# Banded attention: sums in extra value columns, GpSimd subtracting the maxima, and another order

### Which function is being tuned?

```python
def _L0_attn_b_ref(x, Wq, Wk, Wv, Wo, slopes):      # x is layernormed, (8, 512, 128)
    q, k, v = (einsum('bsd,od->bso', x, W).reshape(B, S, 16, 8) for W in (Wq, Wk, Wv))
    scores = einsum('bqhd,bkhd->bhqk', q, k) / sqrt(8)
    scores = scores + slopes[None, :, None, None] * rel[None, None]
    scores = where(abs(pos[:, None] - pos[None, :]) <= 16, scores, -inf)
    out = einsum('bhqk,bkhd->bqhd', softmax(scores), v).reshape(B, S, D)
    return einsum('bsd,od->bso', out, Wo)
```

### Which lines change?

The values get four more columns per block (36 instead of 32), filled with the head masks, so that the product yields the row sums beside the outputs. The transposed weights are now the stationary operand and the values the moving one, so the outputs lie by query and not by column; four TensorE transposes and a ScalarE copy bring them back before the output projection. The reciprocal is taken of 128x32 sums per half. GpSimd adds the negative maxima to the scores, 1024 columns at a time, and ScalarE exponentiates 1024 columns in one instruction without a bias. VectorE, ScalarE, GpSimd and TensorE get another order inside a step.

```diff
 def windowed_values(b, half_):          # TensorE
-    for n in half_spots(half_):
-        ...
-            mm(out_bank[32 * g:32 * (g + 1), lo:hi], vbd[b % 2][:, n * QUAD + g, :, :]..., weights[:, g, at_:at_ + hi - lo], ...)
-    for k in range(2):
-        for g in range(QUAD):
-            last = mm(sum_bank[32 * g:32 * (g + 1), half_ * S // 2:(half_ + 1) * S // 2], head_sum..., span[...], ...)
+    for t in range(2):
+        for g in range(QUAD):
+            for k in range(2):
+                for i in range(QUAD):
+                    n = HALF * half_ + QUAD * t + i
+                    last = mm(bank[4 + half_][32 * i:32 * (i + 1), (QUAD * t + g) * VB:(QUAD * t + g + 1) * VB],
+                              ptb[b % 2][:, g, KW * n + QB * k:KW * n + QB * (k + 1)], vbd[b % 2][:, (n + k) * QUAD + g, :],
+                              start=(k == 0), stop=(k == 1))
+def outputs_to_width(b):                # TensorE, after windowed_scores(b + 1, 1)
+    pe.wait_ge(wo_out, 2 * (b + 1))
+    to_width(tokens(on), bank[4]).then_inc(ot_full, 1)
 ...
+def below_maxima(b, half_):             # GpSimd
+    n = 2 * b + half_
+    for pair in range(2):
+        pool.wait_ge(w_max, 2 * n + pair + 1)
+        ...
+        nc.gpsimd.tensor_tensor(scores, scores, over_, ALU.add).then_inc(w_below, 1)
 def exponentials(b, half_, pair):       # ScalarE
-    for g in (2 * pair, 2 * pair + 1):
-        for i in range(HALF):
-            last = nc.scalar.activation(scores, scores, ACT.Exp, bias=nmb[:, n % 2, g * HALF + i:g * HALF + i + 1])
+    act.wait_ge(w_below, 2 * n + pair + 1)
+    scores = sc[n % 2][:, 2 * pair:2 * pair + 2, :].rearrange("p g s -> p (g s)")
+    nc.scalar.activation(scores, scores, ACT.Exp).then_inc(w_exp, 1)
 ...
-    nc.vector.reciprocal(den, bank[5][:, :]).then_inc(wo_rcp, 1)
-    nc.vector.tensor_tensor(ot, den, bank[4][:, :], ALU.mult).then_inc(wo_out, 1)
+def weighted(b, half_):                 # VectorE, once for each half
+    nc.vector.reciprocal(rcp_, both[:, :, QUAD * DB:VB]).then_inc(wo_rcp, 1)
+    nc.vector.tensor_tensor(on[...], both[:, :, 0:QUAD * DB]..., rcp_..., ALU.mult).then_inc(wo_out, 1)
 # order of VectorE's step b
-normalise y(b+1); scaled(b,0); maxima(b,0); turned(b-1,1); normalise out(b-2); measured x(b+1); normalise x(b+1);
-scaled(b,1); reciprocal and product(b-1); maxima(b,1); add(b-1); turned(b,0); measured out(b-1); measured y(b+2)
+scaled(b,0); normalise y(b+1); maxima(b,0); weighted(b-1,0); turned(b-1,1); normalise out(b-2); measured x(b+1); weighted(b-1,1);
+scaled(b,1); normalise x(b+1); maxima(b,1); add(b-1); turned(b,0); measured out(b-1); measured y(b+2)
 # order at the end of TensorE's step b
-project_outputs(b-1); project_values(b+1); windowed_values(b,0); node_to_tokens(b+2)
+project_outputs(b-1); project_values(b+1); node_to_tokens(b+2); windowed_values(b,0)
 # order of GpSimd's step b
-gain(b+1); spread_values(b); root x(b+1); spread_queries(b+1); root out(b-1); root y(b+2)
+gain(b+1); below_maxima(b,0); spread_values(b); root x(b+1); spread_queries(b+1); below_maxima(b,1); root out(b-1); root y(b+2)
```

More of the change, by code:

```diff
@@ L26 @@
 QUAD = P // VW
+VB = QUAD * DB + QUAD
 MASK = -3.0e38
@@ L157, in hybrid_kernel @@
         ptb = [carve_nodes(QUAD, BLOCKS * KW) for i in range(2)]
-        den, ot = carve_nodes(S), carve_nodes(S)
+        on, ot = carve_nodes(S), carve_nodes(S)
+        sums_rcp = carve_nodes(BLOCKS, QUAD)
         head_cols, head_parts, head_of_col = carve_nodes(QUAD), carve_nodes(QUAD), carve_nodes(QUAD, QUAD)
-        head_sum = carve_nodes(QUAD, DB)
         assert at[0] <= (SLOTS - 1) * B * S
@@ L163, in hybrid_kernel @@
         qbd = [carve(BLOCKS, QUAD, QB) for i in range(2)]
-        vbd = [carve((BLOCKS + 1) * QUAD, QUAD, DB) for i in range(2)]
+        vbd = [carve((BLOCKS + 1) * QUAD, VB) for i in range(2)]
         kpad = [carve(2 * WIN + S) for i in range(2)]
@@ L237, in hybrid_kernel @@
         wo_full, wo_rcp, wo_out = sem("wo_full"), sem("wo_rcp"), sem("wo_out")
+        ot_full, ot_out = sem("ot_full"), sem("ot_out")
+        w_below = sem("w_below")
         b_y, b_x = sem("b_y"), sem("b_x")
@@ L343, in run_b @@
                 step(b, b % 3)
-        def half_spots(h):
-            return [*range(HALF * h + 1, HALF * (h + 1), 2), *range(HALF * h, HALF * (h + 1) + h, 2)]
         def closing(step):
@@ L721, in _ @@
             nc.gpsimd.memset(bias_edge[1][:, :, HALF - 1, KW - WIN:KW], MASK).then_inc(b_edges, 1)
-            pool.wait_ge(b_masks, 4)
+            pool.wait_ge(b_masks, 5)
             own2 = pool_count[0]
@@ L740, in spread_values @@
                 pool.wait_ge(bv_out, b + 1)
-                at_least(pool, wo_full, b - 1)
+                at_least(pool, wo_full, 2 * (b - 1))
                 shape = [P, (BLOCKS + 1) * QUAD, QUAD, DB]
-                nc.gpsimd.tensor_tensor(vbd[b % 2], vc.rearrange("p (n e) -> p n e", e=DB).unsqueeze(2).to_broadcast(shape),
+                nc.gpsimd.tensor_tensor(vbd[b % 2][:, :, 0:QUAD * DB].rearrange("p n (j e) -> p n j e", j=QUAD), vc.rearrange("p (n e) -> p n e", e=DB).unsqueeze(2).to_broadcast(shape),
                                         head_parts.unsqueeze(1).unsqueeze(3).to_broadcast(shape), ALU.mult).then_inc(v_spread, 1)
@@ L753, in spread_queries @@
                                         head_cols.unsqueeze(1).unsqueeze(3).to_broadcast(shape), ALU.mult).then_inc(q_spread, 1)
+            def below_maxima(b, half_):
+                n = 2 * b + half_
+                for pair in range(2):
+                    pool.wait_ge(w_max, 2 * n + pair + 1)
+                    scores = sc[n % 2][:, 2 * pair:2 * pair + 2, :].rearrange("p g (n k) -> p (g n) k", k=KW)
+                    over_ = nmb[:, n % 2, pair * 2 * HALF:(pair + 1) * 2 * HALF].unsqueeze(2).to_broadcast([P, 2 * HALF, KW])
+                    nc.gpsimd.tensor_tensor(scores, scores, over_, ALU.add).then_inc(w_below, 1)
             root("y", 0, 1e-6, 1)
@@ L759, in _ @@
                 if live_b(b):
+                    below_maxima(b, 0)
                     spread_values(b)
@@ L764, in _ @@
                     spread_queries(b + 1, 1)
+                if live_b(b):
+                    below_maxima(b, 1)
                 if live_b(b - 1):
@@ L1005, in _ @@
             pe.wait_ge(wb_in, 32)
-            out_bank, sum_bank, side_bank = bank[4], bank[5], bank[6]
+            side_bank = bank[6]
             pe.wait_ge(b_zero, 3)
-            pe.wait_ge(b_masks, 4)
+            pe.wait_ge(b_masks, 5)
             def to_width(src, dst):
@@ L1029, in windowed_values @@
                 pe.wait_ge(w_turned, 2 * (2 * b + half_ + 1))
[L1030 to L1033, removed]
-                for n in half_spots(half_):
-                    lo, hi = max(QB * (n - 1), 0), min(QB * (n + 1), S)
-                    at_ = lo * 2 + (QB if n else 0)
-                    for g in range(QUAD):
-                        mm(out_bank[32 * g:32 * (g + 1), lo:hi], vbd[b % 2][:, n * QUAD + g, :, :].rearrange("p j e -> p (j e)"),
-                           weights[:, g, at_:at_ + hi - lo], start=(n == 1), stop=(n == BLOCKS))
-                for k in range(2):
-                    for g in range(QUAD):
[L1042 to L1047, removed]
+                at_least(pe, (ot_out, b_x)[half_], b)
+                for t in range(2):
+                    for g in range(QUAD):
+                        for k in range(2):
[4 more added lines that the diff above has]
+                                          start=(k == 0), stop=(k == 1))
+                last.then_inc(wo_full, 1)
             def project(b):
@@ L1063, in project_values @@
                 last.then_inc(bv_full, 1)
+            def outputs_to_width(b):
+                pe.wait_ge(wo_out, 2 * (b + 1))
+                to_width(tokens(on), bank[4]).then_inc(ot_full, 1)
             def project_outputs(b):
-                pe.wait_ge(wo_out, b + 1)
+                pe.wait_ge(ot_out, b + 1)
                 for c in range(C):
-                    last = mm(sum_bank[:, c * P:(c + 1) * P], ot[:, c * P:(c + 1) * P], wot, start=True, stop=True)
+                    last = mm(bank[5][:, c * P:(c + 1) * P], ot[:, c * P:(c + 1) * P], wot, start=True, stop=True)
                 last.then_inc(b_y, 1)
@@ L1088, in _ @@
                     windowed_scores(b, 1)
+                if live_b(b - 1):
+                    outputs_to_width(b - 1)
                 if live_b(b + 1):
@@ L1097, in _ @@
                     project_values(b + 1)
+                if live_b(b + 2):
+                    node_to_tokens(b + 2)
                 if live_b(b):
                     windowed_values(b, 0)
-                if live_b(b + 2):
-                    node_to_tokens(b + 2)
             def step(b, r):
@@ L1188, in exponentials @@
                 n = 2 * b + half_
-                act.wait_ge(w_max, 2 * n + pair + 1)
-                for g in (2 * pair, 2 * pair + 1):
-                    for i in range(HALF):
```

(42 more changed lines are left out.)

### What did one profiled run look like?

The page is one execution under the profiler, slowest core; times in us unless marked ns, Lnnn a source line. Parts: engine busy times, 40 slices in busy tenths (PEclk is TensorE's granted clock), DMA queues, the critical chain, the costliest instruction groups (busy, mean ns, idle before and its releaser), DMA issues.

```text
span 3252.2 us, 69498 instructions
## 1 busy us (share of the span) xinstructions
PE 2917.0 (90%) x20063; PEld 1432.1 (44%) x20063; DVE 2431.0 (75%) x4438; ACT 2086.1 (64%) x4147; POOL 1512.1 (46%) x1660
## 2 busy tenths in 40 slices
PE   6759999999999999996556489999999999999993
PEld 4534444444444444442344334444444444444431
DVE  4548888888888888881577478888888888888852
ACT  2317777777777777774455347777777777777760
POOL 2154555555444444532444345444445555555515
PEclk9969999999999999998666589999999999999996
DMA  3144555555555555541000155555555555555522
GB/s 101 45 110 113 128 125 125 126 123 126 122 124 124 122 123 122 123 106 44 12 28 24 52 123 123 124 124 121 123 122 123 123 126 126 125 125 124 127 66 69
DMA packets 257423, 344.88 MB, mean 106 GB/s; under 512 B 63642, under 2 KB 208558, under 8 KB 238894
## 3 DMA queue, kind: packets, MB, share of 16 engines
q1 hardware_dynamic: 257326, 343.62, 43.9%
HBM read 220.25 MB, written 87.30 MB: 95 GB/s over the span
## 4 chain that ended last, share of the span: by engine, by line
PE 82%; DVE 5%; POOL 4%; issue 4%; DMA 2%; ACT 1%; SPq 1%; POOLq 0%; DVEq 0%; ACTq 0%
PE bank L960 22%; PE bank L979 21%; PE bank L986 21%; PE bank L902 3%; PE bank L936 3%; PE bank L922 3%; PE bank L933 2%; PE bank L911 2%; DVE pt L1391 1%; POOL rstd L608 1%; PE bank L1038 1%; ACT pt L1164 1%; DVE nodes L1438 1%; DVE negm L1344 1%; PE bank L1043 1%
## 5 line engine op out<-in xcount | busy, mean ns | idle before, releaser
L1344 DVE TENSOR_REDUCE negm<-bank 128x1 f32<-128x512 f32 x3072 | 1906.5, 683 | 440.0 <-PE bank L979 438.0
L1164 ACT ACTIVATE pt<-bank 128x512 f32<-128x512 f32 x3072 | 1667.0, 594 | 619.1 <-PE bank L986 579.0
L979 PE MATMUL bank<-arena 96*128 96x512 bf16 x3072 | 1179.3, 385 | 12.2 <-DVE negm L1344 6.6
L986 PE MATMUL bank<-arena 99*128 99x512 bf16 x3072 | 1168.6, 381 | 10.8 <-ACT pt L1164 7.0
L960 PE MATMUL bank<-pt,va 128*32 128x512 f32 x6144 | 768.4, 604 | 0.0
L675 POOL TENSOR_TENSOR qparts<-qh,unit 128x512 bf16<-128x512 f32 x96 | 99.9, 1041 | 952.5 <-ACT qh L1173 952.3
L986 PEld LDWEIGHTS bank<-arena 99*128 99x128 bf16 x3072 | 297.4, 97 | 501.3 <-ACT pt L1164 380.4
L979 PEld LDWEIGHTS bank<-arena 96*128 96x128 bf16 x3072 | 299.9, 98 | 447.6 <-issue 306.1
L960 PEld LDWEIGHTS bank<-pt,va 128*32 128x32 f32 x6144 | 158.4, 109 | 291.8 <-issue 291.4
L1193 ACT ACTIVATE pt<-pt,nmb 128x64 f32<-128x64 f32 x512 | 124.7, 334 | 94.1 <-DVE nmb L1399 94.1
L688 POOL TENSOR_TENSOR o_low<-o_low,rcp_rows 128x512 f32<-128x512 f32 x96 | 122.7, 1278 | 128.5 <-DMA rcp_rows<-reciprocals_between 128.5
(11 more groups left out here) (161 smaller groups left out, 2798.1 us busy)
## 6 DMA issues: line engine op xcount, KB each, us to landing
arena<-parts_between SPq DMA_DIRECT2D x192, 384.0 KB, 5.9
arena<-parts_between SPq DMA_DIRECT2D x192, 256.0 KB, 5.8
parts_between<-qparts SPq DMA_DIRECT2D x96, 384.0 KB, 8.2
parts_between<-kparts SPq DMA_DIRECT2D x96, 384.0 KB, 2.6
xv<-nodes SPq DMA_DIRECT2D x102, 256.0 KB, 2.3
arena<-parts_between SPq DMA_DIRECT2D x192, 128.0 KB, 6.8
rcp_rows<-reciprocals_between SPq DMA_DIRECT2D x768, 32.0 KB, 1.8
wqk<-projections SPq DMA_DIRECT2D x96, 129.0 KB, 2.1
```

What stands on the lines that cost most here:

```text
L979: mm(s_ring[((r * H + h) * C + c) % S_BANKS][:, :], stack_q[r][0:ROWS, h, c * P:(c + 1) * P], stack_k[r][0:ROWS, h, :], start=True, stop=T ...
L986: mm(t_ring[c % T_BANKS][:, :], stack_k[tr_][0:ROWS + PARTS, th, c * P:(c + 1) * P], stack_q[tr_][0:ROWS + PARTS, th, :], start=True, stop ...
L1164: nc.scalar.activation(pt[:, keep(c, tr_, th), :], t_ring[c % T_BANKS][:, :], ACT.Exp, scale=float(DH) ** -0.5).then_inc(exp_done, 1)
L1344: nc.vector.tensor_reduce(out=negm[:, r, c, h:h + 1], in_=s_ring[((r * H + h) * C + c) % S_BANKS][:, :], op=ALU.max, axis=AX.X, negate=Tru ...
```

### How long did it take before?

| what | us |
|---|---|
| time, median of 3 runs (3254.49 to 3255.16) | 3255.0 |
| the profiled execution: its own time, its span | 3254.19, 3252.2 |
| banded stage, one batch element in the steady part (by its repeating rows) | 34.1 to 34.2 |
| of it busy: TensorE, VectorE, ScalarE, GpSimd | 20.3, 26.4, 18.5, 15.0 |
| row sums of one half (L1043, 16 matmuls of 256 columns) | 1.88 |
| weights by values of the other half (L1038, 64 matmuls) | 1.83 |
| scaling and bias of a half (L1391), maxima (L1399), transposes (L1410) | 2.48, 2.33, 2.48 |
| first and second projection at the lower clock (L1052, L1053) | 2.08, 1.66 |
| the same at the higher clock | 1.13, 1.02 |

### What was predicted before the run?

No engine is full; a chain between VectorE and TensorE sets the 34.2 us step. Seven steps save about 6 us, fill and drain 8, less some 3 for hand-overs: about 11 us, so 3244 us, range 3222 to 3264.

### Faster or slower?

Run time went up by 0.88%.

The changed kernel took 3284.0 us (median of 4 runs, 3281.6 to 3285.8) beside 3254.7 us before: a ratio of 1.0088 with a 95% interval of 1.0076 to 1.0100, so slower by about 29 us. The prediction was 3244 us, range 3222 to 3264. The time lies above the range and on the other side.

What follows compares the result with a forecast made beforehand.

Steps and rivals of the forecast that it cites:

- GpSimd rises to about 23 us a step and still fits.: In each step of the stage, GpSimd's busy time was to grow from 15.0 to about 23 us without overfilling it.
- 136 of 32 columns take 2.04 us, so about 1.1 us per half.: TensorE's new product: 64 matmuls of 36 columns, about 1.1 us per half, replacing 2.04 us of products and 1.9 of sums.
- A step of about 33.3 us.: Middle of the stage: a step of 33.3 instead of 34.2 us if the clock rises for some 10 us; seven save about 6.
- Fill and drain 8 us.: Where the stage fills and drains, ScalarE's shorter exponentials were to save about 4 us each, GpSimd's additions in between.
- TensorE's clock stays at 1.2 GHz: Without dense sums TensorE stays slow, scores take 3.69 us in both halves, step about 36.5, time about 3263; slower 0.26.

### Why was the prediction wrong?

The changed kernel is about 29 us slower, 3284.0 against 3254.7 us. The main cause is that GpSimd's new additions hold up a VectorE instruction that lies on the path: with this instruction moved away from them the time fell by 12.9 us. The other is that TensorE's rows of small matmuls break off, most likely for their code: with half as many calls of the new product on top of that, the time fell by another 14.2 us. The forecast was 11 us faster.

- **"GpSimd rises to about 23 us a step and still fits."** This step failed. The busy time was right (22.3 us a step), but fitting by busy time is not enough. VectorE's normalisation of 128x128 f32 from SBUF to SBUF is held until the running GpSimd addition or product ends: four of them took 6.56 us where they had taken 1.69, and the transposes and the second half's scores wait for them. Moving only that normalisation to a place where GpSimd has small work brought it to 1.11 us and the time to 3271.1 us. Giving the subtraction back to ScalarE brought 3264.6 us. Adding only the GpSimd subtraction and the wide exponentials to the old kernel cost 15 us. These three show the first cause, and the first of them shows it by itself. The Trainium skill, Advanced Engine Details and Errata, section VectorE Performance Modes, says that VectorE's second SBUF port is shared with GpSimd, so that GpSimd and VectorE's two-port modes "will interfere/block eachother". The trace agrees for VectorE, and shows no lengthening of GpSimd: its product that lays the values out by head took 3.81 us with and without the collision. The row for this stood in the trace before: 1.69 us for four that take 1.11 when GpSimd is idle.
- **"136 of 32 columns take 2.04 us, so about 1.1 us per half."** Mis-sized: the 136 in the profile are 68 calls, and the new 64 calls show as 128. They took 2.15 us in one half and, without the pauses, 1.3 to 2.3 in the other. Against 2.04 and 1.83 us of products and 1.9 us of sums in each half that still saves, but less than the forecast had.
- **No term at all for code.** TensorE's matmuls broke off in the middle for up to 2.6 us, and two steps with such pauses took 40.5 and 43.4 us where steps without took 37.6 and 37.8. With the normalisation moved and half as many calls for the same columns (half of the weights left out of the product), the time fell from 3271.1 to 3256.9 us. That the pauses are waits for code is read from the packets of the instruction queue and from that run; it is not isolated. Five pauses of more than 1 us inside a row each ended 2.4 to 2.8 us behind a packet, and other packets passed without one. A fourfold number of calls for the sums in the old kernel cost nothing (3253.5 us); TensorE waited there 2.85 us for VectorE's transposes in the same place, and its clock was higher (0.80 in a step, before 0.65), so that run neither shows nor excludes a cost. The packets have about 16 KB (0.41 MB in 25 of them from 1600 to 1840 us before). The Trainium skill, Advanced Engine Details and Errata, section ISA Cache, gives code lines of 16 KB or 256 instructions. A row of 136, 4, 128 and 64 matmuls with as many weight loads is 664 instructions, so an estimate from that page is two to three lines in one go.
- **"A step of about 33.3 us."** With both losses taken away the full steps without a long pause were 34.4 us, no shorter than the 34.2 of before; about 1.1 us a step, some 8 us in seven steps, of the forecast saving did not come. The forecast had some 10 us of high clock in a step, and the mean clock was indeed 0.64 in the changed kernel, but at other rows: the second half's scores took 3.69 us (2.01 before) and the first half's 2.01 us in three steps (3.69 before), and the projections on the path took 2.08 and 1.5 to 1.9 us instead of 1.13 and 1.02. What this cost is open, as no run isolates it; in the old kernel with four times the calls for the sums the mean clock was 0.80, and the step was 34.2 us as at 0.65. The rows below are of the changed kernel, first the first half's scores, then the second half's.

```profile
1665.23 2.01 PE L1033 MATMUL bank<-arena 32*128 32x64 f32 x64
1767.94 3.69 PE L1033 MATMUL bank<-arena 32*128 32x64 f32 x64
```

- **"Fill and drain 8 us."** These are the first steps of the stage, before its rows repeat, and the last ones, in which no new element comes in. Shorter exponentials were to save about 4 us in each. The fill lost 7.0 us (26.6 to 33.6): GpSimd works in order, and its first additions, 3.7 us on the chain of waits, stand before the root that the next element waits for. With the additions alone in the old kernel the fill was 31.0 us, so they explain about 4 of the 7; one of TensorE's pauses, of 1.76 us, lies in the rest. The drain gained 2.7 us.
- **The other side that the forecast named, "TensorE's clock stays at 1.2 GHz" and about 3263 us,** was not what happened: two steps without long pauses had a mean clock of 0.64, before 0.65.

### What carries over to other kernels?

Work given to GpSimd is not priced by whether it fits into its idle time. Look for VectorE instructions that scale f32 from SBUF to SBUF at the same time, as the normalisation here, and see in the trace whether such a row is longer when GpSimd runs beside it than when it doesn't; move the one off the other. A long row of small matmuls, run without a wait, may outrun its own code, so look for breaks inside such rows, and count instructions as well as columns there.

### What did the runs show of the hardware?

- VectorE's f32 normalisation from SBUF to SBUF took 0.34 us when GpSimd was idle and up to 3.85 us beside a 3.81 us GpSimd instruction. All 42 that took more than 0.6 us, in the kernel before, the changed one and three of the runs, ended 0.08 to 0.09 us behind the end of a GpSimd instruction, so these small instructions get in one at a time.
- Two other kinds of VectorE's work beside GpSimd were not held: in the changed kernel's middle, transposes took 0.668 to 0.705 us, and the scaling of banks 0.680 to 0.692 us.
- TensorE went on 2.4 to 2.8 us after a packet of its instruction queue, in all five pauses of more than 1 us inside its rows from 1590 to 1840 us of the changed kernel.
